# Linear attention in a fused block: v's weight transposes in the MLP's output phase, a second PSUM bank for the others, and layer-norm statistics one step earlier

## The diff under test

- The 8 chunks of v's weights come first in the list. Each is transposed after one of the 8 last output tiles of the second MLP (`pe_wv`), into bank 7, and ScalarE copies it. Their loads, and those of the next four chunks, are issued in the MLP.
- All other chunks are transposed into bank 6 (`PU`) with semaphores of their own and copied by ScalarE; VectorE copies no chunk any more.
- The opening of the linear attention mixes layer-norm transposes, v products and the four first q/k chunks. Statistics and roots of its four tiles are all made in the MLP.
- In the steps, a tile's statistics move one step earlier, from behind the masking to behind the copy of v; the roots stay in their step, split from the normalization.

```diff
-LCH = ([("qk", 16 + i) for i in range(4)] + [("qk", 0), ("qk", 8)] + [("qk", 20 + i) for i in range(4)] + [("qk", 1), ("qk", 9)])
+LCH = [("qk", 16 + i) for i in range(8)] + [("qk", 0), ("qk", 8), ("qk", 1), ("qk", 9)]
+NV = 8
...
-    uses = [("w", 0), ("w", 1), ("ln", 0), ("w", 2), ("w", 3), ("ln", 1), ("ln", 2), ("ln", 3)]
-    uses += [("w", c) for c in range(4, 12)]
+    uses = [("w", c) for c in range(NV)] + [("ln", n) for n in range(4)]
...
-        self.PT = self.tb[7]
+        self.PT, self.PU = self.tb[7], self.tb[6]
...
-            self.pool_w(e, 0, LWP)
+            self.pool_w(e, 0, 12)
...
                 i.then_inc(s["mm2"], 1)
+                if g and cl == 1:
+                    self.pe_wv(e, tt)
...
     def pe_lin(self, e):
-        for c in (0, 1):
-            self.pe_w(e, c)
-        self.pe_lnT(e, 0)
-        for c in (2, 3):
-            self.pe_w(e, c)
-        for n in range(1, QN):
+        for n in range(2):
             self.pe_lnT(e, n)
-        for n in range(QN):
+            self.pe_w(e, NV + n)
+        for n in range(2, QN):
+            self.pe_lnT(e, n)
+            self.pe_v(e, n - 2)
+            self.pe_w(e, NV + n)
+        for n in range(2, QN):
             self.pe_v(e, n)
-        for c in (4, 5):
-            self.pe_w(e, c)
         self.pe_qk(e, 0, 0)
         self.pe_qk(e, 0, 1)
-        for c in range(6, 12):
-            self.pe_w(e, c)
...
+    def pe_w(self, e, c):
+        s = self.sems
+        e.wait_ge(s[f"l_wst{w_place(c)}"], 16 * w_count(c))
+        if c > NV:
+            e.wait_ge(s["l_pu"], c - NV)
+        for fc in range(NF):
+            i = e.transpose(self.PU[:, fc * 128:(fc + 1) * 128], self.w_slot(c)[:, fc * 128:(fc + 1) * 128], self.ident[:])
+        i.then_inc(s["l_puw"], 1)
...
-                if g and cl == 1 and tt < 2:
+                if g and cl == 1 and tt < 4:
                     self.dve_lstat(e, tt)
...
-            if q < 3 and 2 <= p < 6:
-                self.dve_lstat(e, (q + 1) * QN + p - 2)
...
             if st + QN < 4 * NF:
                 self.dve_v(e, st + QN)
+            if q < 3 and 1 <= p < 5:
+                self.dve_lstat(e, (q + 1) * QN + p - 1)
             e.wait_ge(s["l_av"], st + 1)
...
             if g and cl == 1:
-                for n in range(2):
-                    self.act_lnorm(e, n)
+                for tt in range(8):
+                    if tt < 4:
+                        self.act_lroot(e, tt)
+                    if tt < 2:
+                        self.act_lnorm(e, tt)
+                    self.act_wv(e, tt)
...
     def act_lin(self, e):
-        self.act_w(e, 1)
-        self.act_lnorm(e, 2)
-        self.act_w(e, 3)
-        self.act_lnorm(e, 3)
+        for n in range(2):
+            self.act_lnorm(e, 2 + n)
+            self.act_w(e, NV + n)
+        for n in range(2, QN):
+            self.act_w(e, NV + n)
         e.wait_ge(s["abr"], 16)
-        self.act_w(e, 5)
         self.act_lqk(e, 0, 0)
         self.act_lqk(e, 0, 1)
-        for c in (7, 9, 11):
-            self.act_w(e, c)
...
             if q < 3 and 2 <= p < 6:
+                self.act_lroot(e, (q + 1) * QN + p - 2)
                 self.act_lnorm(e, (q + 1) * QN + p - 2)
```

More of the change, by code:

```diff
@@ L115, in lin_pt_order @@
             uses.append(("o", st - 1))
-        uses += [("w", c) for c in lin_chunks(st)[0:2]]
         if q < 3 and 3 <= p < 7:
             uses.append(("ln", (q + 1) * QN + p - 3))
-        uses += [("w", c) for c in lin_chunks(st)[2:3]]
     uses.append(("o", LSTEPS - 1))
@@ L168 @@
 m_st m_sh0 m_sh1 m_sh2 m_sh3 m_var m_ln m_rs nrmA nrmB nT ln2d ln2a bnd w1_0 w1_1 w1_2 w1_3 w2 mm1 gelu h2 mm2 m_res b2in b2hi b2lo b2out
-abr aor l_vb l_init l_wst0 l_wst1 l_wst2 l_wst3 l_wst4 l_wst5 l_ptw l_pt l_a l_ae l_qk l_at l_atm l_ds l_S l_Sb0 l_Sb l_av l_nr l_rc l_otm
+abr aor l_vb l_init l_wst0 l_wst1 l_wst2 l_wst3 l_wst4 l_wst5 l_ptw l_pt l_puw l_pu l_a l_ae l_qk l_at l_atm l_ds l_S l_Sb0 l_Sb l_av l_nr l_rc l_otm
 l_vp l_v l_out l_res l_var l_ln l_rs l_nb l_nrm
@@ L592, in pool_lin @@
         self.wait_stage(e, ST_LIN)
+        e.dma_start(out=self.vb[:], in_=self.ab_qkv[2048:3072].unsqueeze(0).broadcast_to([128, 1024])).then_inc(s["l_vb"], 16)
         with self.nc.allow_non_contiguous_dma("small"):
@@ L595, in pool_lin @@
                         allow_slow_non_contiguous=True).then_inc(s["abr"], 16)
-        e.dma_start(out=self.vb[:], in_=self.ab_qkv[2048:3072].unsqueeze(0).broadcast_to([128, 1024])).then_inc(s["l_vb"], 16)
         e.dma_start(out=self.aorow[:], in_=self.ab_out.unsqueeze(0)).then_inc(s["aor"], 16)
-        nw = self.pool_w(e, LWP, 12 + LWB)
+        nw = self.pool_w(e, 12, 12 + LWB)
         for st in range(LSTEPS):
@@ L620, in pool_w @@
             if w_before(nw) is not None:
-                e.wait_ge(s["l_ptw"], PT_ORD["w", w_before(nw)] + 1)
+                self.wait_wT(e, w_before(nw))
             e.dma_start(out=self.w_slot(nw), in_=src).then_inc(s[f"l_wst{w_place(nw)}"], 16)
@@ L624, in pool_w, with wait_wT @@
         return nw
+    def wait_wT(self, e, c):
+        if c < NV:
+            e.wait_ge(self.sems["l_ptw"], PT_ORD["w", c] + 1)
+        else:
+            e.wait_ge(self.sems["l_puw"], c - NV + 1)
     def pe(self, e):
@@ L951, in pe_lin, with pe_wv @@
             self.pe_out(e, LSTEPS - NF + n, self.lob[n % 2])
+    def pe_wv(self, e, c):
+        s = self.sems
+        e.wait_ge(s[f"l_wst{w_place(c)}"], 16 * w_count(c))
+        if c:
+            e.wait_ge(s["l_pt"], PT_ORD["w", c])
+        for fc in range(NF):
+            i = e.transpose(self.PT[:, fc * 128:(fc + 1) * 128], self.w_slot(c)[:, fc * 128:(fc + 1) * 128], self.ident[:])
+        i.then_inc(s["l_ptw"], 1)
     def pe_w(self, e, c):
@@ L955, in pe_w @@
         e.wait_ge(s[f"l_wst{w_place(c)}"], 16 * w_count(c))
-        e.wait_ge(s["l_pt"], PT_ORD["w", c])
+        if c > NV:
+            e.wait_ge(s["l_pu"], c - NV)
         for fc in range(NF):
-            i = e.transpose(self.PT[:, fc * 128:(fc + 1) * 128], self.w_slot(c)[:, fc * 128:(fc + 1) * 128], self.ident[:])
-        i.then_inc(s["l_ptw"], 1)
+            i = e.transpose(self.PU[:, fc * 128:(fc + 1) * 128], self.w_slot(c)[:, fc * 128:(fc + 1) * 128], self.ident[:])
+        i.then_inc(s["l_puw"], 1)
     def pe_lnT(self, e, n):
@@ L981, in pe_qk @@
         if st < NF:
-            e.wait_ge(s["l_pt"], PT_ORD["w", LCH.index(("qk", NF * qi + p))] + 1)
+            e.wait_ge(s["l_pu"], LCH.index(("qk", NF * qi + p)) - NV + 1)
         e.wait_ge(s["l_pt"], PT_ORD["ln", q * QN + 3] + 1)
@@ L1010, in pe_out @@
         e.wait_ge(s["l_pt"], PT_ORD["o", q * NF + NF - 1] + 1)
+        if n == 0:
+            e.wait_ge(s["l_pu"], len(LCH) - NV)
         if n:
@@ L1299, in dve_lin @@
         self.wait_stage(e, ST_LIN)
+        self.dve_lnT(e, 0)
         e.memset(self.Sst[:], 0.0).then_inc(s["l_init"], 1)
-        for i4 in range(QN):
+        for i4 in range(2):
             e.memset(self.v1l[:, i4, :].rearrange("p (h u) -> p h u", u=65)[:, :, 64:65], 1.0)
[L1303 to L1306, removed]
         self.dve_lnT(e, 1)
-        self.dve_lstat(e, 3)
-        self.dve_lnT(e, 2)
-        self.dve_lnT(e, 3)
+        for i4 in range(2, QN):
+            e.memset(self.v1l[:, i4, :].rearrange("p (h u) -> p h u", u=65)[:, :, 64:65], 1.0)
         e.wait_ge(s["l_vb"], 16)
-        for n in range(QN):
+        for n in range(2, QN):
+            self.dve_lnT(e, n)
+            self.dve_v(e, n - 2)
+        for n in range(2, QN):
             self.dve_v(e, n)
-        self.dve_w(e, 4)
         self.dve_qk(e, 0, 0)
         self.dve_qk(e, 0, 1)
-        for c in (6, 8, 10):
-            self.dve_w(e, c)
         for st in range(LSTEPS):
@@ L1369, in dve_lstat @@
     def dve_lstat(self, e, n):
-        if n < 2:
+        if n < 4:
             e.wait_ge(self.sems["fin"], n + 1)
@@ L1378, in dve_lnT @@
                       self.PT[:].rearrange("p (cc u) -> p cc u", u=128)).then_inc(s["l_pt"], 1)
[L1380 to L1383, removed]
     def w_dst(self, c):
@@ L1453, in act_ln2, with act_lroot @@
         e.activation(self.xt(t), self.xt(t), AF.Identity, bias=b[:, 17:18], scale=b[:, 16:17]).then_inc(s["lnout"], 1)
+    def act_lroot(self, e, n):
+        self.act_rs1(e, 4 + n % 4, n, ("l_var", "l_ln", "l_rs", "l_nb"))
     def act_lnorm(self, e, n):
         s, b = self.sems, self.lnb[:, 4 + n % 4, :]
-        self.act_rs1(e, 4 + n % 4, n, ("l_var", "l_ln", "l_rs", "l_nb"))
         if n >= 2:
@@ L1638, in act_lin, with act_wv @@
             self.act_ln2(e, t)
-    def act_w(self, e, c):
+    def act_wv(self, e, c):
         s = self.sems
@@ L1643, in act_w @@
         e.copy(self.w_dst(c), self.PT[:].rearrange("p (cc u) -> p cc u", u=128)).then_inc(s["l_pt"], 1)
+    def act_w(self, e, c):
+        s = self.sems
+        e.wait_ge(s["l_puw"], c - NV + 1)
+        e.copy(self.w_dst(c), self.PU[:].rearrange("p (cc u) -> p cc u", u=128)).then_inc(s["l_pu"], 1)
```

## What the kernel has to compute

```python
x = x + 0.5 * ffn(layernorm(x))      # two layers: local attention + gated MLP
x = x + attn(layernorm(x))           # linear attention, 16 heads of 64
x = x + 0.5 * ffn(layernorm(x))

def attn(x, w_qkv, b_qkv, w_out, b_out):
    q, k, v = split(x @ w_qkv.T + b_qkv)          # w_qkv [3072, 1024]
    q1, k1 = elu(q) + 1, elu(k) + 1
    kv = cumsum(einsum('bhtd,bhte->bhtde', k1, v), axis=2)
    context = einsum('bhtd,bhtde->bhte', q1, kv)
    norm = einsum('bhtd,bhtd->bht', q1, cumsum(k1, axis=2))
    return (context / (norm + 1e-6)) @ w_out.T + b_out   # w_out [1024, 1024]
```

## Baseline

| | before |
|---|---|
| time, median of 3 runs | 3848.93 us |
| profiled execution, time | 3850.74 us |
| profiled execution, span of the slowest core | 3849.0 us |
| TensorE busy | 3337.9 us (87%) |
| VectorE busy | 1746.5 us (45%) |
| ScalarE busy | 1275.7 us (33%) |
| chain that ended last: TensorE | 76% of the span |
| of it the MLP's two products (L845, L834) | 30% and 16% of the span |

### Profiler output for the unedited kernel

One profiled execution on the slowest core, in us unless ns is written; L12 is line 12 of the kernel. 1 busy time (PEld: TensorE's weight loads), 2 busy tenths in 40 slices (PEclk: granted clock), 3 DMA queues, 4 the chain that ended last, 5 costly groups with the idle time before them and its releaser, 6 DMA issues.

```text
span 3849.0 us, 61686 instructions; the slowest of 8 cores (3815.9 to 3849.0 us)
## 1 busy us (share of the span) xinstructions
PE 3337.9 (87%) x19909; PEld 1625.3 (42%) x20256; DVE 1746.5 (45%) x3423; ACT 1275.7 (33%) x2474; POOL 991.6 (26%) x1071
## 2 busy tenths in 40 slices
PE   2888699997896999987788979959999889689999
PEld 1444344443453444433444434524444345334444
DVE  2788422213885322233355558853222278732222
ACT  2666211113663211113343346621111166421110
POOL 3333332212333331101000123333212133333120
PEclk8898799998997999987888989979999899889999
DMA  5000591850002956713100210029456100289392
GB/s 98 27 25 10 56 117 17 76 75 1 2 2 23 127 50 79 88 47 47 17 20 17 63 43 2 2 25 133 42 55 79 18 2 2 23 86 90 54 140 77
DMA packets 413563, 188.17 MB, mean 49 GB/s; under 512 B 379414, under 2 KB 379670, under 8 KB 413260
## 3 DMA queue, kind: packets, MB, share of 16 engines
q0 software_dynamic: 394272, 137.63, 35.1%
q1 hardware_dynamic: 18988, 46.59, 3.7%
HBM read 304.77 MB, written 16.79 MB: 84 GB/s over the span
## 4 chain that ended last, share of the span: by engine, by line
PE 76%; DVE 7%; issue 6%; ACT 4%; POOL 3%; DMA 3%; SPq 1%; DVEq 0%; ACTq 0%; POOLq 0%
PE PS L845 30%; PE PS L834 16%; PE PS L718 9%; PE PS L759 3%; PE PS L988 2%; PE PS L785 2%; PE PS L747 2%; PE PS L1014 2%; PE PS L770 2%; PE PS L1002 2%; POOL a_qpb L527 1%; DVE a_at L1174 1%; DMA c_Q<-c_Q 1%; DMA m_w1b<-fw 1%; PE PS L707 1%
## 5 line engine op out<-in xcount | busy, mean ns | idle before, releaser
L845 PE MATMUL PS<-m_ln,m_w1b 128*128 128x512 bf16 x5392 | 1204.1, 382 | 24.0 <-DVE m_ln L1293 7.8
L845 PEld LDWEIGHTS PS<-m_ln,m_w1b 128*128 128x128 bf16 x5504 | 540.6, 98 | 681.6 <-issue 44.2
L1215 DVE SCALAR_TENSOR_TENSOR m_h<-PS,c_b1a,m_gbf 128x512 bf16<-128x512 f32 (+1 forms) x352 | 264.1, 750 | 870.6 <-ACT m_gbf L1577 870.6
L834 PE MATMUL PS<-m_w2b,m_h 128*128 128x512 bf16 (+1 forms) x2756 | 615.7, 379 | 3.6 <-issue 0.6
L1577 ACT ACTIVATE m_gbf<-PS,c_b1g 128x512 bf16<-128x512 f32 (+1 forms) x352 | 241.8, 687 | 971.9 <-PE PS L845 971.8
L573 POOL DMA_DIRECT2D m_w1b<-fw x352 | 310.2, 889 | 964.0 <-PE PS L845 961.8
L1540 ACT ACTIVATE a_ex<-PS,a_mx 128x640 bf16<-128x640 f32 (+4 forms) x512 | 373.2, 730 | 222.8 <-DVE a_mx L1166 179.9
L718 PE MATMUL PS<-a_wqkv,a_xs 128*128 128x512 bf16 x1473 | 390.9, 400 | 33.6 <-issue 10.1
L834 PEld LDWEIGHTS PS<-m_w2b,m_h 128*128 128x128 bf16 (+1 forms) x2816 | 266.2, 98 | 347.7 <-issue 44.1
L1166 DVE TENSOR_REDUCE a_mx<-PS 128x1 f32<-128x640 f32 (+4 forms) x512 | 375.3, 734 | 45.8 <-PE PS L750 35.7
L1174 DVE TENSOR_TENSOR a_at<-PS,c_maskf 128x640 bf16<-128x640 bf16 (+4 forms) x512 | 228.9, 447 | 220.2 <-PE PS L759 215.8
(11 more groups left out here) (156 smaller groups left out, 3257.0 us busy)
## 6 DMA issues: line engine op xcount, KB each, us to landing
m_w1b<-fw POOLq DMA_DIRECT2D x336, 256.0 KB, 7.2
m_w2b<-fw POOLq DMA_DIRECT2D x84, 256.0 KB, 14.4
a_wqkv<-fw_qkv POOLq DMA_DIRECT2D x32, 384.0 KB, 13.7
n_xio<-x SPq DMA_DIRECT2D x16, 512.0 KB, 3.6
x_xr<-x SPq DMA_DIRECT2D x16, 512.0 KB, 4.7
x2spill<-c_X SPq DMA_DIRECT2D x16, 512.0 KB, 2.7
x_xr<-x2spill SPq DMA_DIRECT2D x16, 512.0 KB, 5.2
y<-c_X SPq DMA_DIRECT2D x16, 512.0 KB, 6.3
```

The source lines that it names most:

```text
L834: i = e.matmul(reg, self.h2[0:kj, j, tt * 128:(tt + 1) * 128], self.w2b[0:kj, j, oh * 512:(oh + 1) * 512], start=(j == 0), stop=(j == NH - 1))
L845: i = e.matmul(reg, w[:, fc, :], self.ln2[:, fc, off:off + 512], start=(fc == 0), stop=(fc == NF - 1))
L1215: e.scalar_tensor_tensor(self.h2[0:wj, j, th * 512:(th + 1) * 512], self.pa[r % 3][0:wj, :], self.b1a_pp[0:wj, l * NH + j:l * NH + j + 1], ...
```

## Timing with the edit

New time over old: 0.971, so faster.

The time fell by 2.9%: ratio 0.971, 95% interval 0.9694 to 0.9726, about 112 us of 3850.
| | before | after |
|---|---|---|
| span of the profiled execution | 3849.0 us | 3735.6 us |
| first transposes of the opening to the first step | 51.6 us | 22.6 us |
| first quarter (8 steps) | 143.9 us | 98.7 us |
| second quarter | 113.3 us | 94.2 us |
| third quarter | 112.8 us | 89.7 us |
| fourth quarter, first 7 steps | 80.7 us (74.5 to 80.7 over the cores) | 77.4 us (76.4 to 77.4) |

The account below looks back on a forecast made before the run. It took TensorE to limit the MLP's output tiles, one PSUM bank's handoffs the opening, and statistics ahead of roots the long steps. Terms: 4.5 - 24 - 24 - 20 = -64 us, so 3785 us, range 3753 to 3820.

Parts of the forecast that it names:

- 24 us for the statistics: Linear-attention steps preparing the next quarter's tiles: statistics moved a step earlier return about 3 of 4.9 us, 8 x 3 = 24 us.
- 20 us for the bank: First quarter: weight transposes no longer wait for the bank the attention output holds, about 5 us a step, 4 x 5.
- net 20 us for opening and MLP: Opening of the linear attention saves about 24 us, transposes moved into the MLP's last output tiles add 4.5 us.
- The opening: Opening of the linear attention: from 51.6 us to 25 to 28 us, since two banks overlap copies; saves about 24 us.
- The cost in the MLP: Second MLP's last output tiles: eight groups of transposes move in at an estimated 0.55 us each, +4.5 us.
- The way to a slower time: MLP output tiles: weight chunks land too late, TensorE pauses and falls to half clock; 3870 us, chance of slower 0.03.

## Afterwards

### Why the prediction was wrong

I forecast 64 us less, 3785 us in a range of 3753 to 3820; it became 112 us less, 3736 us.

**What made the kernel faster.** The main cause is the place of the layer-norm statistics. In the kernel before, with nothing else changed, the move of the statistics took off about 55 of the 112 us (0.9857 of the time before); with the statistics alone put back, the changed kernel lost about 50 us. The second PSUM bank is worth about 22 us: with all transposes in one bank again the changed kernel took 0.9768 of the time before in place of 0.971. The rest, about 34 us, is the difference between the kernel with the statistics alone moved and the changed kernel on one bank: v's transposes in the MLP and the shorter opening, with all chunks copied by ScalarE. By stretch of the traces of the slowest cores: opening 29.0 us less, first quarter 45.2, second and third 42.2, fourth 3.3, against 3.1 us more in the MLP. That adds up to 117 us; the spans differ by 113.4, and the other 3 us lie outside these stretches.

Held against these shares, the forecast had 24 us for the statistics, which gave 50 to 55; 20 us for the bank, which gave 22; and net 20 us for opening and MLP, which with all that hangs on them gave 34.

**The step that failed: the statistics, "of these 4.9 us I expect about 3 back, because roots and normalization stay".** The forecast took a long step (15.5 us) and a plain one (10.6 us) of the third quarter, put 3 of the 4.9 us between them down to the statistics, and multiplied by eight steps: 24 us. Three things in that were wrong.

First, the row read was not of such a step. The 15.5 us lie between the output products of the sixth and the seventh step, and the seventh takes no statistics for the next quarter (VectorE has those of a finished output tile there). These are the two stretches in the table of busy time (stretch, length, TensorE's busy time first, granted clock third from the end):

```profile
2095.55:2111.05 15.50, 15.12 (x81) 7.09 (x83) 8.04 (x19) 5.60 (x10) 0.53 (x2) 0.72 0.09 35
2111.05:2121.64 10.59, 10.53 (x72) 5.42 (x73) 5.79 (x13) 3.59 (x6) 0.54 (x2) 1.00 0.00 0
```

In the longer one TensorE is busy 15.12 of 15.50 us, at a mean granted clock of 0.72. So the 4.9 us were hardly a wait. Most of them were work at the lower clock (an output product of eight matmuls takes 3.52 us there and 1.83 us in the plain step), and some of them the transposes of a tile that was normalized in the step before.

Second, roots and normalization stay in the step, but not on its path. Before, they stood behind mask and statistics, so that ScalarE came to the next exponentials 5.6 us after the key/query product. With the statistics a step earlier they start as soon as k is copied and run under the q product of 1.83 us; 0.8 us of them sticks out. A step of the third quarter that has the statistics fell from 16.3 to 11.7 us, by 4.6 and not 3.

Third, the number of steps. The forecast counted twelve steps with statistics and priced eight: those of the first quarter stand in it at nothing, and the statistics gave 13 us there in the kernel before and 15.7 in the changed one. And the second and third quarter have a fifth long step, the seventh. In the third quarter the steps from the third on took 16.3, 16.3, 16.3, 18.1 and 13.4 us before, and 11.1, 11.7, 11.7, 11.7 and 11.2 us after.

**The clock was left out.** The forecast took TensorE's work as fixed. But in the long steps TensorE waited for ScalarE (3.3 us ahead of the layer-norm transposes) and its granted clock fell: its mean over the third quarter was 0.88 before and 1.00, the 2.4 GHz level, after. The two levels show in single rows: a v product of eight matmuls takes 3.38 us early in the new opening and 1.89 us at its end. The Trainium skill, "TensorE: Matmul & The Clock Gate", section "HAM oscillation", tells of a kernel whose waits for DMA put the array back to the lower clock, so that each next group of matmuls starts cold. Here the wait is for ScalarE, and the rows agree in part: behind the same wait the layer-norm transposes took 1.01 us in the fourth step of the third quarter (2057.35) and 0.61 us in the sixth (2089.60). Putting the statistics back added 18.2 us to the third quarter, 10.1 of it as idle time and 8.1 as slower work. Filling TensorE's wait in the kernel before with 200 useless matmuls made its two middle quarters 13.9 us shorter, at clock 0.97 and 0.98. A removed wait was thus paid back 1.8 times (18.2 over 10.1 us), and the forecast counted it once. The whole change shows the same in these two quarters: 42.3 us less, of them 23.8 us idle time.

**First quarter: 20 us forecast, 45.2 measured.** The forecast named the bank held by the attention output, and priced it for four steps. Before, TensorE waited 21.5 us for that copy, in seven steps. With the statistics already moved and one bank, it still waited 10.3 us for that copy and 6.3 us for the copies of chunks ahead of layer-norm transposes; with the second bank 1.1 us for chunk copies were left, and the quarter was 23.6 us shorter. So the price of the bank was near, and what was missing are the 13.0 us that came with the statistics and 8.6 us that came with v's transposes and the opening, without a change in the order of the steps' own work. The Trainium skill, "Perfetto Trace Analysis", section "Optimizing Tensor Performance", advises to rotate independent matmul groups through different PSUM banks so that one's copy overlaps the next group; the waits here agree.

**What was right.** The opening was forecast to save about 24 us, at 25 to 28 us; it takes 22.6 us and saved 29.0. With one bank it took 27.5 us, so the second bank is worth 4.9 us of that. The cost in the MLP was put at 4.5 us and is 3.1: a group takes the 0.55 us that were estimated, but the eighth lies in a wait, and small gaps between the output tiles are gone. The way to a slower time, chunks that land too late for the output tiles, did not come true: over those 80.7 us TensorE is busy throughout, at clock 1.00.

**What stays open.** The shares of the stretches don't add up exactly to those of the changes, since stretches moved whose own code had not: the second quarter took 94.2 us with two banks and 92.5 with one, and the fourth quarter's first seven steps took 74.5 to 80.7 us on the eight cores of one execution of the kernel before. Why the 8.6 us of the first quarter came is open too. How much of the shorter opening comes from the transposes in the MLP, how much from the roots and statistics made there and how much from the copies that moved to ScalarE, was not separated.

### What to carry to other kernels

When a small job on a helper engine stands at the head of a step, follow the chain of waits through every engine behind it before pricing it: what counts is not its length but what queues behind it, and under which long product that could run instead. Before a difference between two steps is priced, look at the granted clock of both, and at what each of them holds. Where TensorE is near its limit, price a removed wait as two terms, the wait and the work that afterwards runs at the higher granted clock (here 10.1 and 8.1 us). A single PSUM bank for unrelated transposes ties their order together; a second one is worth it when waits for the other user's copy show in the rows.

### What the runs showed of the hardware that was not expected

Useless work can shorten a kernel: 200 more matmuls in TensorE's waits took 13.9 us off two quarters, as the granted clock rose from 0.89 and 0.88 to 0.97 and 0.98. And the same step of the first quarter, with the same order of work on one bank, took 20.6 us with the statistics alone moved and 15.5 us with v's transposes in the MLP as well. The table of busy time of that step (the fifth) in the two kernels:

```profile
1824.10:1844.70 20.60, 16.09 (x98) 8.59 (x99) 7.51 (x18) 8.54 (x13) 2.18 (x5) 0.67 0.25 40
```

```profile
1796.00:1811.50 15.50, 10.66 (x98) 6.57 (x98) 7.49 (x18) 8.54 (x13) 2.18 (x5) 1.00 0.34 52
```

TensorE did the same 98 matmuls in 16.09 us at clock 0.67 and in 10.66 us at 1.00; VectorE and ScalarE were busy for the same time in both. So a part of a kernel can move by 5 us a step without a change in its own code. What decides which of the two a step becomes is not shown. It is not simply the clock with which the step begins: its first four transposes take 0.40 us in both kernels, and in the one with 15.5 us the step just before took 20.7 us at clock 0.67.
